# A graph network's edge stage: edge-feature products as pairs of 64-row tiles

**Profiler page.** The page is one execution under the profiler, slowest core; times in us unless marked ns, Lnnn a source line. Parts: engine busy times, 40 slices in busy tenths (PEclk is TensorE's granted clock), DMA queues, the critical chain, the costliest instruction groups (busy, mean ns, idle before and its releaser), DMA issues.

```text
span 2508.4 us, 50217 instructions
## 1 busy us (share of the span) xinstructions
PE 2320.5 (93%) x16053; PEld 1828.7 (73%) x16053; DVE 1935.7 (77%) x4467; ACT 1651.2 (66%) x3119; POOL 1636.1 (65%) x1581
## 2 busy tenths in 40 slices
PE   7889999999999999999999994689999999999973
PEld 3369999999999999999999994245555554555542
DVE  6648888888888877888888989998788784446663
ACT  1158888888888889899999995354577661012232
POOL 0277777777777777777777771456666673777773
PEclk9989999999999999999999997799999999999996
DMA  6465555555555556656666662254555635766652
GB/s 218 168 208 170 169 170 170 170 170 170 170 169 171 170 167 186 184 166 185 187 182 185 185 179 86 80 145 127 139 151 143 173 93 175 260 237 210 209 160 80
DMA packets 276172, 422.54 MB, mean 168 GB/s; under 512 B 127618, under 2 KB 198548, under 8 KB 273860
## 3 DMA queue, kind: packets, MB, share of 16 engines
q0 software_dynamic: 90368, 281.11, 37.9%
q1 hardware_dynamic: 170028, 116.99, 15.2%
q10 hardware_dynamic: 15512, 21.17, 2.4%
HBM read 354.78 MB, written 64.37 MB: 167 GB/s over the span
## 4 chain that ended last, share of the span: by engine, by line
PE 70%; DVE 9%; POOL 7%; DMA 4%; issue 4%; ACT 3%; ACTq 1%; DVEq 0%; SPq 0%; POOLq 0%
PE banks L975 22%; POOL gathered L800 7%; PE banks L952 7%; PE banks L1063 5%; PE banks L989 4%; PE banks L962 4%; PE banks L963 4%; PE banks L991 4%; PE banks L949 4%; PE banks L950 3%; PE banks L1089 3%; PE banks L938 3%; PE banks L859 3%; DVE codes L1999 2%; PE banks L1037 2%
## 5 line engine op out<-in xcount | busy, mean ns | idle before, releaser
L800 POOL DMA_INDIRECT gathered<-p_table,src_t x784 | 768.5, 980 | 279.8 <-issue 192.4
L800 POOL DMA_INDIRECT gathered<-hop_table,src_t x576 | 584.8, 1015 | 356.2 <-issue 154.9
L975 PE MATMUL banks<-w_hi,hidden_hi 128*128 128x256 f32 x1568 | 458.3, 292 | 4.0 <-ACT banks L1312 3.8
L975 PE MATMUL banks<-w_lo,hidden_hi 128*128 128x256 f32 x1568 | 441.8, 282 | 0.0
L975 PE MATMUL banks<-w_hi,hidden_lo 128*128 128x256 f32 x1568 | 441.2, 281 | 0.0
L1440 ACT CAST counts<-banks 128x686 f32 (+3 forms) x382 | 295.7, 774 | 172.0 <-PE banks L1037 72.0
L1785 DVE TENSOR_TENSOR room<-banks,gate 128x512 f32<-128x512 f32 x392 | 265.5, 685 | 76.8 <-PE banks L975 75.8
L821 POOL TENSOR_TENSOR msg_lo<-room,msg_hi 128x512 fp32r<-128x512 f32 x196 | 249.7, 1274 | 95.2 <-ACT msg_hi L1305 94.2
L1298 ACT ACTIVATE hidden_hi<-banks 128x512 fp32r<-128x512 f32 x392 | 235.0, 600 | 115.1 <-PE banks L952 112.5
L1037 PE MATMUL banks<-codes,low_hot 128*128 128x343 f16 (+3 forms) x958 | 240.2, 333 | 70.5 <-DVE codes L1999 54.5
L975 PEld LDWEIGHTS banks<-w_hi,hidden_hi 128*128 128x128 f32 x1568 | 297.3, 190 | 6.0 <-issue 4.2
(11 more groups left out here) (224 smaller groups left out, 5302.1 us busy)
## 6 DMA issues: line engine op xcount, KB each, us to landing
ea<-in_edge_attr SPq DMA_DIRECT2D x196, 128.0 KB, 3.2
counts_saved<-counts SPq DMA_DIRECT2D x16, 1568.0 KB, 9.6
ring<-counts_saved SPq DMA_DIRECT2D x16, 1568.0 KB, 7.4
gathered<-p_table,src_t POOLq DMA_INDIRECT x784, 3.7
p_table<-p_t ACTq DMA_DIRECT2D x48, 256.0 KB, 2.7
hop_table<-parts SPq DMA_DIRECT2D x12, 896.0 KB
gathered<-hop_table,src_t POOLq DMA_INDIRECT x576, 2.9
x_saved<-x_room SPq DMA_DIRECT2D x7, 896.0 KB, 6.0
```

What stands on the lines that cost most here:

```text
L800: pool.indirect_dma_start(out=rows[:, n % slots, j, :], out_offset=None, in_=table[:, :], in_offset=bass.IndirectOffsetOnAxis(ap=src_t[:, ...
L975: last = nc.tensor.matmul(banks[:, 4 + half, j % 2 * H:(j % 2 + 1) * H], lhs, rhs, start=False, stop=n == len(products) - 1, skip_group_ch ...
```

**Timings so far.**

| | before |
|---|---|
| median of three runs | 2508.29 us |
| profiled execution, its own time | 2510.16 us |
| its span in the profile | 2508.4 us |
| TensorE busy, share of the span | 2320.5 us, 93% |
| VectorE busy | 1935.7 us, 77% |
| ScalarE busy | 1651.2 us, 66% |
| GpSimd busy | 1636.1 us, 65% |
| mean granted clock of TensorE | 0.971 |

**Computes.**

```python
ei = concat([x[src], edge_attr], -1)            # E x (256 + 64)
core = maximum(ei @ W1 + b1, 0) @ W2 + b2       # E x 256
gate = sigmoid(ei @ Wg + bg)
agg = segment_sum(gate * core, dst, N)
x = layernorm(x + layernorm(agg + x) * gamma + beta)
h = x, twice: h = segment_sum(h[row] * norm, col, N)   # two hops over edges and self loops
x = layernorm(x + log_softmax(h @ W.T + b))
```

**Patch.** The raw edge features are transposed first: one transpose takes two tiles of 128 edges, so that the features of one tile land on partitions 0 to 63 and those of the other on 64 to 127. They are split after that, from the accumulator bank into `ea_hi` (ScalarE) and `ea_lo` (VectorE), each 128 partitions by 256 edges; the earlier rounding and subtraction ahead of the transpose and the copy behind it go. The three products high x high, low weight x high and high weight x low (low x low is left out) are then issued on 64 contraction rows each, alternately on partitions 0 to 63 and 64 to 127, into two different banks. A bank of the hidden stage holds two edge tiles and both halves of the hidden features, where it held four tiles and one half. The gate products come before the gathered rows are turned, and wait for both seeds of the gate banks. The order of the tiles of a group in the index tables changes to fit.

```diff
+        ea_hi = at("ea_hi", EDGE_AT + 14336, [P, 2, 2 * P], F32R)
+        ea_lo = at("ea_lo", EDGE_AT + 16384, [P, 2, 2 * P], F32R)
...
             def turn_ea(turn, s, g):
-                pe.wait_ge(S["ea_split"], g + 1)
+                pe.wait_ge(S[f"ea_loaded{s}"], 16 * (turn + 1))
                 wait_count(pe, S["ea_ready"], g)
-                for j in range(TILES):
-                    last = nc.tensor.transpose(banks[:, 7, j * P:(j + 1) * P],
-                                               ea_split[:, s, j, :, :].bitcast(F32).rearrange("p b d -> p (b d)"), ident[:, :])
+                for m in range(2):
+                    last = nc.tensor.transpose(banks[:, 7, m * P:(m + 1) * P],
+                                               ea[:, s, 2 * m:2 * m + 2, :].rearrange("p b d -> p (b d)"), ident[:, :])
                 last.then_inc(S["ea_turned"], 1)
+            EA_PARTS = ((w_e_hi, ea_hi), (w_e_lo, ea_hi), (w_e_hi, ea_lo))
+
+            def hidden_of_ea(turn, s, g):
                 pe.wait_ge(S["ea_ready"], g + 1)
+                wait_count(pe, S["hidden_ready"], 2 * g)
+                for k in range(KC):
+                    for n, (w, e) in enumerate(EA_PARTS):
+                        for half in range(2):
+                            rows = rows_of_half(half)
+                            nc.tensor.matmul(banks[:, half, 2 * k * P:2 * (k + 1) * P], w[rows, k * P:(k + 1) * P],
+                                             e[rows, s, :], start=k == 0 and n == 0, stop=False, skip_group_check=True)
+
+            def gate_of_ea(turn, s, g):
+                pe.wait_ge(S["gate_seeded"], 2 * g + 2)
+                for m in range(2):
+                    for n, (w, e) in enumerate(EA_PARTS):
+                        for half in range(2):
+                            rows = rows_of_half(half)
+                            last = nc.tensor.matmul(banks[:, 2 + half, m * H:(m + 1) * H], e[rows, s, m * P:(m + 1) * P],
+                                                    w[rows, H:H2], start=False, stop=n == 2, skip_group_check=True)
+                            if m == 1 and n == 2:
+                                last.then_inc(S["gate_product"], 1)
+            def hidden_of_rows(turn, s, g):
                 pe.wait_ge(S[f"p_gathered{s}"], 16 * TILES * (turn + 1))
-                for k in range(KC):
-                    columns = slice(k * P, (k + 1) * P)
-                    wait_count(pe, S["hidden_ready"], 2 * g + k - 1)
-                    nc.tensor.matmul(banks[:, k, :], w_e_hi[:, columns], ea_turned_sb[:, s, :], start=True, stop=False)
-                    nc.tensor.matmul(banks[:, k, :], w_e_lo[:, columns], ea_turned_sb[:, s, :], start=False, stop=False)
-                    for j in range(TILES):
-                        last = nc.tensor.matmul(banks[:, k, j * P:(j + 1) * P], gathered[:, s, j, columns], ident[:, :],
-                                                start=False, stop=j == TILES - 1, is_transpose=True)
+                for half in range(2):
+                    for k in range(KC):
+                        for m in range(2):
+                            at_column = (2 * k + m) * P
+                            last = nc.tensor.matmul(banks[:, half, at_column:at_column + P],
+                                                    gathered[:, s, 2 * half + m, k * P:(k + 1) * P], ident[:, :],
+                                                    start=False, stop=True, is_transpose=True, skip_group_check=True)
                     last.then_inc(S["hidden_product"], 1)
...
             def edge_steps(scatter_stage, looped):
                 def step(i, s):
                     at_group(core_product, i, s, 0)
-                    at_group(hidden_product, i, s, 2)
-                    at_group(gate_product, i, s, 2)
+                    at_group(hidden_of_ea, i, s, 2)
+                    at_group(gate_of_ea, i, s, 2)
+                    at_group(hidden_of_rows, i, s, 2)
                     at_group(scatter_stage, i, s, -1)
                     at_group(turn_ea, i, s, 4)
...
-            def round_ea(turn, s, g):
-                act.wait_ge(S[f"ea_loaded{s}"], 16 * (turn + 1))
-                wait_count(act, S["ea_turned"], g - 1)
-                nc.scalar.copy(ea_split[:, s, :, 0, :], ea[:, s, :, :]).then_inc(S["ea_rounded"], 1)
-            def copy_ea(turn, s, g):
+            def upper_ea(turn, s, g):
                 act.wait_ge(S["ea_turned"], g + 1)
                 wait_count(act, S["gate_product"], 2 * (g - 1))
-                nc.scalar.copy(ea_turned_sb[:, s, :], banks[:, 7, :]).then_inc(S["ea_ready"], 1)
+                nc.scalar.copy(ea_hi[:, s, :], banks[:, 7, 0:2 * P]).then_inc(S["ea_upper"], 1)
...
             def lower_ea(turn, s, g):
-                dve.wait_ge(S["ea_rounded"], g + 1)
-                nc.vector.tensor_tensor(ea_split[:, s, :, 1, :], ea[:, s, :, :], ea_split[:, s, :, 0, :].bitcast(F32),
-                                        ALU.subtract).then_inc(S["ea_split"], 1)
+                dve.wait_ge(S["ea_upper"], g + 1)
+                nc.vector.tensor_tensor(ea_lo[:, s, :], banks[:, 7, 0:2 * P], ea_hi[:, s, :].bitcast(F32),
+                                        ALU.subtract).then_inc(S["ea_ready"], 1)
...
-                at_group(lower_ea, i, s, 5)
+                at_group(lower_ea, i, s, 3)
```

More of the change, by code:

```diff
@@ L250, in gnn_kernel @@
         ea = at("ea", EDGE_AT + 12288, [P, 2, TILES, DE])
-        ea_turned_sb = at("ea_turned_sb", EDGE_AT + 14336, [P, 2, GROUP], F32R)
+        ea_hi = at("ea_hi", EDGE_AT + 14336, [P, 2, 2 * P], F32R)
+        ea_lo = at("ea_lo", EDGE_AT + 16384, [P, 2, 2 * P], F32R)
         gate = [at("gate0", EDGE_AT + 18432, [P, TILES, H]), at("gate1", 107136, [P, TILES, H])]
@@ L260, in gnn_kernel @@
         msg_hi = at("msg_hi", 91712, [P, STEP, HP], F32R)
-        ea_split = at("ea_split", 102784, [P, 2, TILES, 2, DE], F32R)
         p_t = at("p_t", 91712, [P, P_SLOTS, H2])
@@ L391, in gnn_kernel @@
         xa_turned xa_ready p_product p_ready banks_opened
-        ea_rounded ea_split ea_turned ea_ready hidden_product hidden_upper hidden_ready
+        ea_turned ea_upper ea_ready hidden_product hidden_upper hidden_ready
         gate_product gate_seeded gate_ready core_seeded core_done msg_ready msg_upper msg_split0 msg_split1 hot_ready scattered agg_added
@@ L433, in over_groups, with place_of, rows_of_half @@
                 step(g // 2, g % 2)
+        def place_of(j):
+            return 2 * (j % 2) + j // 2
+        def rows_of_half(half):
+            return slice(half * DE, (half + 1) * DE)
         def msg_of(table, s, half):
@@ L656, in load_ea @@
                 g = 2 * i + s
-                wait_count(sp, S["ea_split"], g - 1)
+                wait_count(sp, S["ea_turned"], g - 1)
                 if isinstance(g, int):
@@ L872, in turn_table @@
                         last = nc.tensor.transpose(banks[:, 6 + s, j * R:(j + 1) * R],
-                                                   index_rows[0:R, table, s, j:GROUP:TILES], ident[0:R, 0:R])
+                                                   index_rows[0:R, table, s, place_of(j):GROUP:TILES], ident[0:R, 0:R])
                 last.then_inc(S["tables_turned"], 1)
@@ L940, in turn_ea @@
                 last.then_inc(S["ea_turned"], 1)
-            def hidden_product(turn, s, g):
+            EA_PARTS = ((w_e_hi, ea_hi), (w_e_lo, ea_hi), (w_e_hi, ea_lo))
+            def hidden_of_ea(turn, s, g):
                 pe.wait_ge(S["ea_ready"], g + 1)
-                pe.wait_ge(S[f"p_gathered{s}"], 16 * TILES * (turn + 1))
-                for k in range(KC):
-                    columns = slice(k * P, (k + 1) * P)
-                    wait_count(pe, S["hidden_ready"], 2 * g + k - 1)
-                    nc.tensor.matmul(banks[:, k, :], w_e_hi[:, columns], ea_turned_sb[:, s, :], start=True, stop=False)
-                    nc.tensor.matmul(banks[:, k, :], w_e_lo[:, columns], ea_turned_sb[:, s, :], start=False, stop=False)
-                    for j in range(TILES):
-                        last = nc.tensor.matmul(banks[:, k, j * P:(j + 1) * P], gathered[:, s, j, columns], ident[:, :],
-                                                start=False, stop=j == TILES - 1, is_transpose=True)
+                wait_count(pe, S["hidden_ready"], 2 * g)
[5 more added lines that the diff above has]
+                                             e[rows, s, :], start=k == 0 and n == 0, stop=False, skip_group_check=True)
@@ L954, in hidden_product, with core_product @@
                     last.then_inc(S["hidden_product"], 1)
-            def gate_product(turn, s, g):
+            def core_product(turn, s, g):
                 for half in range(2):
[L959 to L964, removed]
@@ L966, in core_product @@
-            def core_product(turn, s, g):
-                pe.wait_ge(S["hidden_ready"], KC * (g + 1))
-                for half in range(2):
```

(22 more changed lines are left out.)

**After the run.** The edit cost 5.2% of the run time.

The kernel takes 2640.22 us after the change (median of eight runs, 2638.80 to 2643.63), against 2508.74 us before: 1.0525 times as long, with a 95% interval of 1.0513 to 1.0536.

A forecast was written before the change was run, and what follows sets the result against it. TensorE was taken to bound the edge stage at about 7.0 us a group. A fall to 6.55 to 6.6 us gave 0.43 x 196 = about 84 us off 2,508, so 2425 us, range 2385 to 2500.

The forecast's parts named there:

- Pairs run at the same time: Edge stage on TensorE: two 64-row products overlap, so a pair costs one 0.117 us slot, twelve pairs 1.40 us a group.
- The strongest way to be slower: Edge-feature products: the halves run one after the other, +0.76 us a group, about 2655 us; slower was given 0.17.
- TensorE's work falls by 0.4 to 0.6 us a group: Edge-feature work on TensorE: from 2.2 to 1.6 us a group, less 0.1 to 0.2 us for switches and imperfect overlap.
- the 0.12 us that the sum gave them: Edge-feature products on TensorE: one 0.117 us slot per pair, twelve pairs making 1.40 us a group.
- the allowance of 0.1 to 0.2 us for switches and imperfect overlap: TensorE in the edge stage: an estimated cost of one slot each for row-form switches and imperfect overlap of pairs.
- 0.63 us: TensorE's saving per group from the cheaper edge-feature products and transposes; if all were kept, the kernel would take 2385 us.
- A loop through ScalarE: Edge stage: gate products wait for ScalarE's seeds before the rows are turned, so not all freed time is kept.
- 6.55 to 6.6 us on a group: Edge stage: expected time per group after the change, from about 7.0 us, taking about 84 us off the kernel.

**Why the prediction was wrong.**

The prediction said 2425 us, faster; the kernel takes 2640 us. Point by point:

- **Pairs run at the same time: right.** Twelve 64-row products start in 0.82 us, a pair each 0.12 us, like one 128-row product before. The strongest way to be slower that it named, halves one after the other, for about 2655 us, came near the time by luck: the trace rules that mechanism out.
- **TensorE's work falls by 0.4 to 0.6 us a group: right in sign, too large.** With only ScalarE's core seeds moved earlier, TensorE is busy without a break from 500 to 900 us and a group takes 6.68 us instead of 7.0, so 0.3 us. The pairs cost the 0.12 us that the sum gave them; the term that was too small is the allowance of 0.1 to 0.2 us for switches and imperfect overlap. In the trace one visit to 64-row tiles costs about 0.3 us: the way in 0.21 instead of 0.12 us, the first pair 0.23 instead of 0.12, the way out 0.21 instead of 0.12. That takes 0.63 us to about 0.3. The Trainium skill's "TensorEngine Tiling (Array Packing)", Key Properties, says that a change of the tiling mode drains TensorE; the trace agrees, with these three numbers.
- **A loop through ScalarE was seen, but the wrong one: the step that failed.** The prediction put 6.55 to 6.6 us on a group by adding up each engine's work, and closed its loop through the gate products' wait for the gate's seeds. That wait came to 0.6 us in all between 300 and 1400 us. The one that the prediction left out came to 103.6 us: the core product's wait for its own seeds, ScalarE's copies of the bias into the banks that the core product adds to. The prediction never asked what the gate products had covered where they stood. ScalarE needs 2.1 us from the first turned half of the hidden rows to the first core seed (rectify, one cast of a message, rectify, seed), and the next core product waits for that seed. Before, TensorE had 2.9 us of work in that time, about 1.0 of it the gate products (706.78 to 707.81), and 0.8 us were to spare. With the gate products ahead of the rows TensorE runs out of work after 1.5 us (701.28 to 702.79 in the changed kernel), and they lengthen the way from the core product to the rows as well. The loop sums to 7.65 us a group: 2.10 for ScalarE up to the first core seed, 3.11 for the core product, 1.62 for the pairs of the hidden stage and of the gate, 0.60 for the first half of the turned rows, 0.22 to pass on. TensorE's own work for a group is the 6.68 us that it takes with the seeds early.

**The main cause of the 131 us** is this order. With the gate products alone moved ahead of the rows in the old kernel, it took 2658 us instead of 2509. With them put back behind the rows in the changed kernel it took 2522 us instead of 2640, and with the order kept but ScalarE's core seeds moved ahead of its two rectifications 2487 us. So with the core seeds early the change gains 22 us, less than the 0.3 us x 196 = 63 us of the undisturbed stretch: between 900 and 1510 us TensorE waits 18.0 us for the gate's seeds and 5.7 us for the core's. What takes the rest, and how much either wait would give back, was not tested.

**What to carry to other kernels.**

When an engine at 100% gets its work reordered, ask of each block that moves what other engine's chain it was hiding; write down the loop (who releases whom, round to the start) for the new order, and not only the sum of each engine's work. Two engines that both show growing idle time, each released by the other, can be such a loop, and the remedy can be a few short instructions in a third place. A cheaper product form can lose its gain to the switches if it is entered twice in a step: here the second visit cost 0.4 us of TensorE's time a group, where the form had saved 0.3.

**What the runs showed of the hardware.**

- Two 64-row, 256-column products into two banks cost what one 128-row product costs (0.12 us a pair), with their weight loads hidden.
- A visit to 64-row tiles has a price of its own: a second visit in each group raised TensorE's work from 6.68 to 7.08 us. In one visit the way in took 0.21 us, the first pair 0.23 and the way out 0.21, each in place of 0.12.
- The releaser of a weight load can mislead: the list of waits of the changed kernel, 300 to 1300 us, put 121.3 us on VectorE's low part of the hidden rows ("PEld banks L995 <- DVE hidden_lo L1789") and 94.2 us on ScalarE's seeds for the matmuls of that line. With the seeds alone moved, the first is gone from the list and 1.2 us is left of the second.
